# Attention and mixture of experts in one kernel: softmax low halves to GpSimd, expert weights split by a converting load and VectorE

**Profile.** How to read it: one execution, slowest core, us unless ns; L and a number is a source line. 1 busy time by engine, 2 the same in 40 slices (tenths; PEclk the granted TensorE clock), 3 DMA queues, 4 the chain that set the end, 5 groups by cost and what they waited for, 6 DMA issues and landing times.

```text
span 344.5 us, 6629 instructions
## 1 busy us (share of the span) xinstructions
PE 214.3 (62%) x2234; PEld 145.9 (42%) x2235; DVE 222.5 (65%) x518; ACT 194.1 (56%) x362; POOL 138.4 (40%) x147
## 2 busy tenths in 40 slices
PE   0217745788988673684610038879997999799500
PEld 0104523465656452562510014556664656565300
DVE  0875766689778999487772006657775676767326
ACT  1225731887878899433410007768785787768422
POOL 8891000066316642204777740333333233423402
PEclk9999995987578996555555559999999899999955
DMA  5515638224354012000113110111111011111064
GB/s 141 141 49 175 179 86 249 81 91 109 95 142 148 30 70 91 2 0 26 54 61 105 49 50 12 40 46 28 58 46 42 25 46 46 43 36 45 1 228 137
DMA packets 38248, 26.74 MB, mean 78 GB/s; under 512 B 16318, under 2 KB 35140, under 8 KB 38228
## 3 DMA queue, kind: packets, MB, share of 16 engines
q1 hardware_dynamic: 33168, 15.89, 16.9%
q0 software_dynamic: 4192, 10.51, 9.3%
q10 hardware_dynamic: 868, 0.08, 0.2%
HBM read 17.07 MB, written 9.85 MB: 78 GB/s over the span
## 4 chain that ended last, share of the span: by engine, by line
PE 29%; DVE 18%; ACT 17%; DMA 12%; issue 11%; POOL 9%; SPq 2%; ACTq 1%; POOLq 0%; DVEq 0%
PE bank L721 23%; POOL routed L518 9%; PE bank L935 4%; DVE QE L1214 3%; ACT P L651 3%; DVE QE L1221 3%; DMA KS<-parts 3%; ACT QE L684 3%; ACT QE L688 3%; DMA parts<-QKX 2%; DVE ve L985 2%; DMA expert_out<-YS,XG 2%; DMA wr_sb<-in_L_ffn_Wr_dram 2%; DMA VB<-expert_out 2%; DVE C L1230 1%
## 5 line engine op out<-in xcount | busy, mean ns | idle before, releaser
L531 POOL DMA_INDIRECT expert_out<-YS,XG x39 | 40.2, 1031 | 85.2 <-DVE YS L1217 81.9
L721 PE MATMUL bank<-WE,XGT 128*128 x234 | 59.2, 390 | 9.2 <-issue 8.2
L684 ACT ACTIVATE QE<-bank 128x512 f32<-128x512 f32 x39 | 23.3, 597 | 48.1 <-PE bank L721 46.9
L691 ACT ACTIVATE QE<-bank 128x512 f16<-128x512 f16 x78 | 45.8, 589 | 7.8 <-PE bank L935 7.7
L1149 DVE TENSOR_TENSOR PL<-P,PH 128x512 f16<-128x512 f32 x32 | 29.9, 936 | 15.8 <-ACT PH L653 15.3
L1204 DVE COPY XGT<-bank 128x256 f16<-128x256 f16 x39 | 11.4, 291 | 38.5 <-PE bank L903 38.3
L721 PEld LDWEIGHTS bank<-WE,XGT 128*128 128x128 f16 x234 | 22.0, 99 | 30.3 <-issue 12.8
L1221 DVE TENSOR_TENSOR QE<-QE 128x512 f16<-128x512 f32 x39 | 27.0, 692 | 9.3 <-ACT QE L688 8.2
L721 PE MATMUL bank<-WE,QE 128*128 x312 | 32.4, 247 | 0.7 <-DVE YS L1217 0.7
L1214 DVE TENSOR_TENSOR QE<-QE,bank 128x512 f32<-128x512 f32 x39 | 26.8, 687 | 8.6 <-ACT QE L684 8.0
L481 POOL TENSOR_TENSOR WE<-WS,WE 128x1024 f16<-128x1024 f32 x8 | 17.1, 2135 | 37.2 <-ACT WE L626 37.2
(11 more groups left out here) (174 smaller groups left out, 491.2 us busy)
## 6 DMA issues: line engine op xcount, KB each, us to landing
parts<-QKX SPq DMA_DIRECT2D x24, 128.0 KB, 2.3
XG<-routed SPq DMA_DIRECT2D x39, 64.5 KB, 1.9
WS<-in_L_ffn_Wg_dram POOLq DMA_DIRECT2D x8, 256.0 KB, 3.2
WS<-in_L_ffn_Wu_dram POOLq DMA_DIRECT2D x8, 256.0 KB, 3.2
WS<-in_L_ffn_Wd_dram POOLq DMA_DIRECT2D x8, 256.0 KB, 4.1
KS<-parts SPq DMA_DIRECT2D x4, 512.0 KB
VB<-expert_out SPq DMA_DIRECT2D x4, 512.0 KB, 5.2
QE<-parts SPq DMA_DIRECT2D x16, 96.0 KB
```

Of the source, the lines that this page charges most:

```text
L531: pool.indirect_dma_start(out=expert_out[:, :], out_offset=bass.IndirectOffsetOnAxis(ap=XG[:, u, 2 * D:XW].bitcast(I32), axis=0), in_=YS[: ...
L684: act.activation(SG[:, p, :], bank[p][:, :], ACT.Silu).then_inc(s_silu, 1)
L691: return act.activation(HT[:, p, k, :], bank[4 + p][:, :].bitcast(F16)[:, H * k:H * k + H], ACT.Copy)
L721: return pe.matmul(o, a, b, start=start, stop=stop, skip_group_check=True)
```

**Timings so far.**

| what | value |
|---|---|
| time, median of 3 (lowest to highest) | 346.44 us (346.19 to 348.14) |
| profiled execution: its time, its span | 346.64 us, 344.5 us |
| mean granted TensorE clock, share of full speed | 0.811 |
| busy share of the span: TensorE, VectorE, ScalarE, GpSimd | 62%, 65%, 56%, 40% |
| chain that ended last: TensorE, VectorE, ScalarE, transfers, GpSimd | 29%, 18%, 17%, 12%, 9% |

**Task.**

```python
# q, k, v: 2 batches of 512 after a reshape, 16 heads; blocks of 64 rows see their own block and the one before
scores = jnp.einsum('bhnrd,bhncd->bhnrc', qb, kc)
scores = jnp.where(valid, scores, neg_inf)
attn = jax.nn.softmax(scores, axis=-1)
out = jnp.einsum('bhnrc,bhncd->bhnrd', attn, vc)
...
x = x + jnp.tanh(g_xattn[0]) * attention(layernorm(x), ctx, ctx)
...
topk_logits, topk_idx = jax.lax.top_k(y @ Wr + br, 2)     # y = layernorm(x)
topk_w = jax.nn.softmax(topk_logits, axis=-1)
for e in range(8):                                        # Wg, Wu: 128x512, Wd: 512x128
    h = silu(y @ Wg[e]) * (y @ Wu[e])
    out = out + gates[..., e:e + 1] * (h @ Wd[e])
x = x + jnp.tanh(g_ffn[0]) * out
```

**Patch.** Three things change in the attention part. GpSimd forms the low halves PL in place of VectorE. The values are read by the matmuls straight from VB; ScalarE's copy of them into VR is gone. The high halves of the expert weights are no longer made by ScalarE: GpSimd issues a second load of each weight from memory, which converts to float16 on its way into WE; the float32 load moves to SyncE's queue, and VectorE forms the low halves, half an expert in each tile.

```diff
+        def load_expert(e):
+            sp, w = nc.sync, WS[:, e % 2]
+            sp.dma_start(w[:, 0, :], Wg[e]).then_inc(s_ws[e % 2], 16)
+            sp.dma_start(w[:, 1, :], Wu[e]).then_inc(s_ws[e % 2], 16)
+            sp.dma_start(w[:, 2, :].rearrange("p (c n) -> p c n", c=HC),
+                         Wd[e].rearrange("(c p) n -> p c n", p=P)).then_inc(s_ws[e % 2], 16)
+        def load_high(e):
+            pool, at = nc.gpsimd, e * EW
+            pool.dma_start(WE[:, at:at + H], Wg[e]).then_inc(s_wh[e % 2], 16)
+            pool.dma_start(WE[:, at + H:at + 2 * H], Wu[e]).then_inc(s_wh[e % 2], 16)
+            pool.dma_start(down_half(e, 0), Wd[e].rearrange("(c p) n -> p c n", p=P)).then_inc(s_wh[e % 2], 16)
...
             write_parts(3)
+            load_expert(0)
+            load_expert(1)
...
+            def next_expert(e):
+                sp.wait_ge(s_wl[e % 2], e // 2)
+                load_expert(e)
             for q in (2, 3):
+                next_expert(2 * q - 2)
                 sp.wait_ge(s_st[1], 4 * (q - 2) + 4)
                 load_stack(q)
+                next_expert(2 * q - 1)
+            next_expert(6)
+            next_expert(7)
...
             # GpSimd
             def follow(t):
-                if t % 2 and t != NT - 1:
-                    e = t // 2
-                    low_halves(e)
-                    if e + 2 < E:
-                        pool.wait_ge(s_wl[e % 2], e // 2 + 1)
-                        load_expert(pool, e + 2, e % 2)
+                for gp in (0, 1):
+                    half = slice(512 * gp, 512 * gp + 512)
+                    pool.wait_ge(s_ph[gp], t + 1)
+                    pool.tensor_tensor(PL[:, t % 2, half], P32[:, gp, :], PH[:, t % 2, half], ALU.subtract).then_inc(s_pl[gp], 1)
+                e = t // 2 + 2
+                if t % 2 and e < E:
+                    pool.wait_ge(s_wl[e % 2], e // 2)
+                    load_high(e)
-            low_halves(E - 1)
...
             # ScalarE
-                    values(t + 1)
-                if t % 2 and t != NT - 1:
-                    weights_high(t // 2)
...
             # TensorE
-                        mm(..., PH[:, t % 2, col:col + 64], VR[:, t % 4, at_v:at_v + 36],
+                        mm(..., PH[:, t % 2, col:col + 64], VB[:, t, 4 * g + r, :],
...
             # VectorE
+            def low_half(e, k):
+                dve.wait_ge(s_ws[e % 2], 48 * (e // 2 + 1))
+                dve.wait_ge(s_wh[e % 2], 48 * (e // 2 + 1))
+                at, chunks = e * EW + H * k, slice(2 * k, 2 * k + 2)
+                dve.tensor_tensor(WE[:, at + 2 * H:at + 3 * H], WS[:, e % 2, k, :], WE[:, at:at + H], ALU.subtract)
+                down = dve.tensor_tensor(down_half(e, 1)[:, chunks, :],
+                                         WS[:, e % 2, 2, :].rearrange("p (h n) -> p h n", h=HC)[:, chunks, :],
+                                         down_half(e, 0)[:, chunks, :], ALU.subtract)
+                if k == 1:
+                    down.then_inc(s_wl[e % 2], 1)
...
-                for gp in (0, 1):
-                    half = slice(512 * gp, 512 * gp + 512)
-                    dve.wait_ge(s_ph[gp], t + 1)
-                    dve.tensor_tensor(PL[:, t % 2, half], P32[:, gp, :], PH[:, t % 2, half], ALU.subtract).then_inc(s_pl[gp], 1)
                 if t > 0:
                     if t > 1:
                         dve.wait_ge(s_o, t - 1)
                     normalise(t - 1)
                 if t > 1:
                     after_attention(t - 2)
+                low_half(t // 2, t % 2)
```

More of the change, by code:

```diff
@@ L133, in flamingo_gated_block @@
         VB = sb("VB", [P, NT, HEADS, 36], F16)
-        VW = HEADS * 36
-        VR = sb("VR", [P, 4, VW], F16)
         VBf = VB[:, :, :, :].rearrange("p t h w -> p (t h w)")
@@ L475, in _ @@
                 pool.memset(QE[:, v].rearrange("p g s r t -> p (g s r t)").bitcast(F32), 0.0).then_inc(s_zeros[v], 1)
[L477 to L485, removed]
             def lead(t):
@@ L490, in follow @@
             def follow(t):
-                if t % 2 and t != NT - 1:
-                    e = t // 2
-                    low_halves(e)
-                    if e + 2 < E:
-                        pool.wait_ge(s_wl[e % 2], e // 2 + 1)
-                        load_expert(pool, e + 2, e % 2)
-            load_expert(pool, 0, 0)
-            load_expert(pool, 1, 1)
+                for gp in (0, 1):
[6 more added lines that the diff above has]
+                    load_high(e)
+            load_high(0)
+            load_high(1)
             for p_ in (0, 1):
@@ L619, in normed_out @@
                 act.activation(XN2T[:, q % 2, :], xt_bank[q][:, :], ACT.Copy).then_inc(s_x2ev, 1)
[L621 to L631, removed]
             def shift(t):
@@ L640, in lead @@
                     shift(0)
-                    act.wait_ge(s_lo, 3 * NQ)
-                    values(0)
             def follow(t):
@@ L672, in _ @@
             rsqrt(s_rv, 2, s_rrs, tiles(BATCHES[1]))
-            weights_high(E - 1)
             act.wait_ge(s_gin, 1)
@@ L834, in products @@
                         r1, at = 64 * (r % 2), 36 * (2 * g + r // 2)
-                        col, at_v = 256 * g + 64 * r, 36 * (4 * g + r)
-                        mm(bank[4 + t % 2][r1:r1 + 64, at:at + 36], PH[:, t % 2, col:col + 64], VR[:, t % 4, at_v:at_v + 36],
+                        col = 256 * g + 64 * r
+                        mm(bank[4 + t % 2][r1:r1 + 64, at:at + 36], PH[:, t % 2, col:col + 64], VB[:, t, 4 * g + r, :],
                            g == 0 and r < 2)
-                        pv = mm(bank[4 + t % 2][r1:r1 + 64, at:at + 18], PL[:, t % 2, col:col + 64], VR[:, t % 4, at_v:at_v + 18], False, True)
+                        pv = mm(bank[4 + t % 2][r1:r1 + 64, at:at + 18], PL[:, t % 2, col:col + 64], VB[:, t, 4 * g + r, 0:18], False, True)
                 pv.then_inc(s_pv, 1)
```

**Estimate beforehand.** Stacked keys were taken to bound attention until about 89 us, then ScalarE, with VectorE fuller in the last tiles. Savings of 2 and 3 us less 0.5 us gave 346.4 - 4.5 = about 342 us, between 337 and 347.5.

**Effect.** Run time went up by 1.3%.

The changed kernel takes 352.29 us (median of 10, 348.16 to 355.36) against 346.4 us before, a ratio of 1.0131 with a 95% interval of 1.0087 to 1.0174: slower. The profiled execution took 353.06 us, with a span of 351.3 us; its mean granted TensorE clock is 0.795. Ratios here compare undisturbed executions only, while medians are over all, so the two can differ by up to a per cent.

What follows compares the result with a forecast made beforehand.

Steps and rivals of the forecast that it cites:

- The sum: Whole kernel: 5 us off the attention tiles less 0.5 us charged at the start, 346.4 - 4.5 = about 342 us.
- the start of attention: First tiles: gives nothing back; GpSimd enters its loop at about 65 us, expert weights cross queues twice; 0.5 us charged.
- six middle tiles: Middle of attention: VectorE then needs about 4.9 us a tile, so 0.35 us off each, 2 us.
- the last four: Last attention tiles, where VectorE with the routing work added is the fuller engine: 3 us off.
- The pace of the tiles: Attention after about 89 us: ScalarE sets some 5.3 us a tile; the change takes about 1.4 us of its work away.
- The rival reading of these waits: Attention, from the experiments: data supply sets the end; changed kernel without last two key loads takes 340 to 345 us.
- The strongest way to slower: Attention: twice the weight traffic lands the key load 5 us later, or engines wait on each other; about 350 us, slower 0.19.
- The other half: Attention: VectorE stands for weights while GpSimd stands for VectorE on every second tile, eating the gain; then about 350 us.
- Behind attention: After attention: GpSimd's scatters, unbroken from 158.25 to 198.03 us, merely start earlier; no separate gain priced.

**Why the prediction was wrong.**

**The sum, term by term.** The prediction charged 0.5 us for the start of attention and took 2 us off six middle tiles and 3 us off the last four, together 4.5 us less. The traces show the changed kernel 4.6 us behind at tile 2, 5.7 at tile 12, 5.4 at tile 14 and 5.7 when the scatter is released. The start thus cost some 4 us more than was charged, the middle tiles gave nothing on balance, and the last four gave none of the 3 us. The main cause of the slowdown is the late start; the second is that GpSimd's subtractions hold up VectorE's instructions, for which the prediction had no term.

**The pace of the tiles: right in part.** The prediction took 1.4 us a tile from ScalarE and expected 0.35 us a tile in the middle of attention. That ScalarE held the tiles back there is borne out: tiles 2 to 5 took 4.24 us each against 5.40 us before, and with ScalarE's value copy alone taken off the kernel before, 4.74 us. VectorE's wait for the softmax weights, 10.5 us between 89 and 158 us, is gone, as forecast, but VectorE now waits 12.5 us for TensorE's products. Over eight tiles the gain does not last: with the last two key loads left out of both kernels, these take 41.11 us in the changed one and 40.85 us in the one before.

**The start: the step that failed.** "The start gives nothing back" and "I charge 0.5 us" stand in the prediction; this term was mis-sized, 0.5 us for a measured 4.6, and this is the main cause of the slowdown. Two gates, each of which holds up all tiles behind it, close there. SyncE issues the first expert's float32 load at 58.40 us, behind the part writes; VectorE, in order, stands 6.1 us for it, until 66.57 us, and everything it does for the next tiles stands behind. GpSimd's first low half of the softmax weights comes at 65.37 us, since its program writes token numbers ahead of the loop and these wait for the part writes; before, VectorE formed it at 62.20 us. The prediction had seen GpSimd's 65 us, and did not ask who now waits for GpSimd; it had not looked at when SyncE would reach the first weight load. Tile 2 starts 4.6 us late. With the two float32 loads issued when the inputs had landed, and the token numbers put behind the loop, and nothing else altered, tile 2 starts at 68.30 us in place of 73.94, the scatter's row numbers come at 156.63 us in place of 163.46, and the kernel goes from a ratio of 1.0131 (1.0087 to 1.0174) to 0.9883 (0.9832 to 0.9934) of the time before; by the medians it is level, 347.69 against 348.32 us. VectorE's instructions stayed nearly as stretched beside GpSimd's as they were (1,038 and 672 ns on average against 1,033 and 710). One gate alone gave a part: with only the loads moved, among the inputs, the chain went through GpSimd's late entry, the row numbers came at 160.89 us, and the ratio was 1.0104 (1.0022 to 1.0185).

**Why the faster tiles did not make it up.** The stacked keys of tiles 8 to 11 are fetched when tile 3 has its scores, those of tiles 12 to 15 when tile 7 has them; in the changed kernel this took 13.3 and 14.7 us from the first issue to the first use. It issued the loads at 79.03 and 102.47 us (75.83 and 99.22 before), got the keys at 92.34 and 117.16 us, and TensorE stood 2.6 and 3.3 us for them. What the tiles between had gained, 3.5 and 2.1 us, was lost at these two places, and the late start had moved the first request by 3.2 us. But the loads are only one of two limits there: with both left out, the two tiles still came 7.84 us after the tile ahead of them, in place of 8.80 and 10.31, with a VectorE product stretched to 2.70 us in the chain there. The kernel before with the value copy taken off ScalarE, and nothing else, lost its gain in the same wait: tile 5 came 2.25 us earlier, then the keys were waited for, whose load here took 16.1 us, and the ratio was 0.996 (0.9917 to 1.0003).

**The rival reading of these waits fell.** The key loads do not make the difference between the two kernels: with the last two left out of both kernels the changed one takes a ratio of 1.003 (0.9982 to 1.0079) and the one before 0.9921 (0.9879 to 0.9964), still about 1.1% apart, and of the 4.8 us between their row numbers (159.86 and 155.11 us) 3.6 are there at tile 4 already.

**VectorE and GpSimd: the term that was missing.** The prediction took VectorE's durations as fixed, and its new subtractions as 32 of 512 columns; they are 16 of 512 and 16 of 256, less work, and yet VectorE's busy total rose from 222.5 to 225.6 us. VectorE's instructions with two inputs in SBUF are stretched beside GpSimd's subtractions: the product of sums and reciprocals takes 0.29 us alone and up to 2.71 us, the weight subtraction of 512 columns 0.68 us alone and 1.03 us on average. With GpSimd filling in place of subtracting, for slightly more time, VectorE's busy total fell to 207.5 us, the means to 292 and 678 ns, and the ratio to 0.9955 (0.9907 to 1.0003) in spite of the late start. This cost also ate the 3 us of the last four tiles: from tile 12 to 14 the changed kernel needed 17.80 us (18.04 before), with a norm instruction of 2.69 us on the chain, and with the fill, where that instruction took 0.34 us, 14.35 us. The kernel before paid this too, in its own subtractions (936 ns on average against 690 ns alone, while GpSimd worked on the expert weights). The change moved the cost to other instructions and raised it, by an estimate from these means: about 8 us before (32 times 246 ns), about 12 us now (16 times 355 and 16 times 418 ns). The Trainium skill, "SBUF — State Buffer", section "Who interferes with whom", says that a VectorE instruction with two SBUF inputs contends with a GpSimd instruction that reads SBUF, not with one that only writes it; the trace agrees, 2.71 against 0.29 us, and so does the fill, 292 ns.

**The strongest way to slower, as it was put,** named the key load landing 5 us later by twice the traffic. It came 3.1 us later (92.34 against 89.20), and the load itself had not grown: 13.3 us from its first issue to the keys' first use, 13.4 before. It came later because it was asked for later. The other half, VectorE standing for weights and GpSimd for VectorE, came in part: VectorE stood for weights once, 6.1 us at the start, and GpSimd stood for VectorE six times, 10.8 us in all, ahead of its weight loads; what the latter cost is not shown. The 350 us given for that side were near the 352.29 us measured, for the most part for another reason.

**Behind attention** nothing happened, as forecast: scatter and row loads run from the row numbers on, and the first rows of the experts reach TensorE 5.8 us later (208.87 against 203.08), which is what attention was late.

What stays open: how the kernel would fare with both the start freed and the blocking removed was not tried. Since either alone brings the time level with the kernel before (347.69 and 347.12 us), the times do not rank the two causes; the start is put first because the loss stands in the trace at tile 2 already and because freeing it took back 6.8 us at the row numbers against 5.0. Nor were the token numbers moved alone, so that it is not known how the loss at the start splits between the two gates. How far the kernel with the freed start is ahead of the one before is not settled either: its executions spread from 343.66 to 351.68 us.

**What to carry to other kernels.**

When work moves to an engine, or a load to a queue, ask first at what time that engine or queue reaches it: what stands ahead of it in program order, and what that waits for, became the new start of the loop here and cost more than the loop gained. In a loop fed by transfers that the loop itself triggers, a faster step can be lost again in the wait for the transfer if the trigger does not come earlier; read the trigger and the landing before pricing the step. VectorE and GpSimd durations are read with the other engine's state beside them, since a subtraction moved from one to the other can stretch the instructions that stay behind: here a product went from 292 to 710 ns on average.

**What the runs showed of the hardware that was not expected.**

A VectorE product of 128x128 took 2.71 us, over nine times its 0.29 us, and ended 0.16 us behind the second of two GpSimd subtractions in a row (87.84 and 87.68 us): it was not let in between the two. GpSimd writing constants for as long left it at 292 ns. Nor did this befall only instructions with two inputs: one of 128x8 that reads a single tensor took 2.69 us beside two subtractions and 0.34 us beside fills.

After one of TensorE's two waits for keys its clock was lower than in the kernel before. The changed kernel's stretches (us busy of the stretch by engine, then the granted clock, DMA share and GB/s):

```profile
89.00:98.00 9.00, 6.42 (x94) 4.54 (x89) 5.95 (x14) 4.02 (x10) 4.33 (x6) 0.63 0.80 167
...
104.00:115.00 11.00, 7.76 (x139) 5.54 (x135) 10.68 (x18) 7.12 (x16) 7.60 (x8) 0.86 0.92 156
115.00:125.00 10.00, 7.84 (x90) 5.53 (x91) 5.54 (x13) 3.15 (x7) 4.16 (x5) 0.50 0.78 154
```

The kernel before:

```profile
89.00:98.00 9.00, 8.80 (x98) 6.09 (x98) 6.61 (x16) 5.79 (x11) 5.07 (x5) 0.50 0.28 91
```

Behind the 3.31 us that TensorE stood for keys up to 117.16 us the granted clock is 0.50, the 1.2 GHz level, where the kernel before had 1.00 in the same stretch; the first mask matmul there took 0.61 us against 0.38 at 108 us, and tile 10 took 5.76 us where tiles 8 and 11 took 4.32 and 4.21; by tile 12 this was made up again. Behind the first wait, 2.6 us up to 92.34 us, it was not so: the stretch from 89 to 98 us shows 0.63, and the kernel before, which stood only 0.6 us for these keys, shows 0.50 in it.
